# Decoder layer on 8 cores: the seam in two halves, earlier levels and gate input, third-layer weights prepared later, x1 added on TensorE, lags summed for both halves

### Which function is being tuned?

```python
def reference(x, ids, ctx, ...):             # x: 4 x 256 x 256, float32
    x = x + attn(layernorm(x), ...)          # state-space layer
    x = x + xattn(layernorm(x), ids, ctx)    # experts, chosen by token id
    x = x + ffn(layernorm(x), ...)           # routed linear attention
    return x

# attn: xBC = silu(causal_conv4(x @ W_in)); 64 heads of 8; dt = softplus(...)
#       y = sum over earlier tokens of (C_i . B_j) * decay_ij * dt_j * x_j + D * x_i
#       yz = y * silu(z); yz * rsqrt(mean(yz**2) + EPS) * norm_w @ W_out.T
# xattn: y = (silu(x @ Wg[e].T) * (x @ Wu[e].T)) @ Wd[e].T with e = expert_of(id); Wg = Wu = Wd = ctx
# ffn: x is transposed, so the sequence axis is the batch axis of length 4:
#      x = silu(x_prev * w0 + x * w1); q = silu(x @ Wq), k = x @ Wk, v = x @ Wv, g = x @ Wg
#      rotary q, k; r = argmax(softmax(v . router)), q scaled by score / count of equal r so far
#      o = tril(q . k where r is equal) @ v; out = (silu(g) * groupnorm(o)) @ Wout
```

### What does the change do?

- First layer, past products: instead of 16 matmuls of 32 columns in two groups, four of 448 columns, one for each sequence in its own 32 rows; ScalarE copies the result to `cb_rows`, TensorE transposes it twice and ScalarE copies it again.
- The matmul of z, the own transposes and the own C times B product stand ahead of the projection of unit 5, and z goes to bank 1. Levels 0 and 1 stand earlier, in banks 5 and 1. The seam is made in two halves of 256 channels rather than in 384 and 128.
- GpSimd prepares the third layer's weights after the second layer's `rs2`; before, it did so ahead of `w_heads` and the expert masks. The masks are now ahead of `w_heads`.
- x1 is added to the experts' sum by a matmul with the identity in the experts' bank; the third normalisation reads that bank, and ScalarE copies it to `x2`.
- Third layer: the counts are summed in another way; `v` is laid out for all lags, so that one multiplication covers all lags of a half, and each addition covers both halves. The numbers of `keep_warm` matmuls near them are smaller, and some banks are others.

```diff
-WARM_START, WARM_GATE, WARM_NORM, WARM_MASK, WARM_ROUTE, WARM_VALUES, WARM_HEADS = (11, 2, 2, 2), (2, 1), 8, 2, 6, 4, (3, 3)
+WARM_START, WARM_GATE, WARM_NORM, WARM_MASK, WARM_ROUTE, WARM_VALUES, WARM_HEADS = (11, 2, 2, 2), (2, 1), 8, 2, 6, (2, 4), (1, 2)
...
+        cb_rows = sb("cb_rows", PAST)
...
+        Z_BANK = 1
+        LEVEL_BANKS = (5, 1, 1)
+        SEAM_BANKS = (7, 2)
+        HALF_HID = HID // 2
         TOK_BANKS = (4, 0)
-        YZT_BANKS = (6, 0)
-        VAR_BANKS = (4, 6)
-        WARM_BANK = UNIT_BANKS[1]
+        YZT_BANKS = (5, 0)
+        X2_BANK, K_BANK, O3_BANK = 3, 2, 7
+        WEIGHT_BANKS, VAR_BANKS = (2, 1), (4, 0)
+        WARM_BANK = UNIT_BANKS[0]
...
-            pe.wait_ge(in_z, 16)
-            pe.wait_ge(hT_own_ready, B)
-            pe.wait_ge(own_taps, HALO * MX)
-            for kd in range(KD):
-                mm = pe.matmul(PS[:, 5, :], hT_own[:, kd, :], w_z[:, kd, :], start=(kd == 0), stop=(kd == KD - 1))
-            mm.then_inc(z_ps, 1)
-            past_channels(5)
-
-            def past_products(pair):
-
-                pe.wait_ge(xc_ready, pair * (MZ + 1) + 1)
-                if pair:
-                    pe.wait_ge(cb_past_sb, C)
-                else:
-                    pe.wait_ge(cb_own_sb, 1)
-                for b in range(2 * pair, 2 * pair + 2):
-                    for c in range(C):
-                        mm = pe.matmul(past_psum(c, b), xc[:, MB, b, c * P:c * P + ROWS[c]],
-                                       xc_own[:, MC, b * OWN:(b + 1) * OWN], start=True, stop=True)
+            def past_products():
+
+                pe.wait_ge(xc_ready, MZ + 2)
+                pe.wait_ge(cb_own_sb, 1)
+                for b in range(B):
+                    mm = pe.matmul(PS[b * OWN:(b + 1) * OWN, 3, 0:PAST], xc_own[:, MC, b * OWN:(b + 1) * OWN],
+                                   xc[:, MB, b, :], start=True, stop=True)
+                mm.then_inc(cb_rows_ps, 1)
+
+            def past_products_turned():
+
+                pe.wait_ge(cb_rows_sb, 1)
+                for c in range(C):
+                    mm = pe.transpose(past_psum(c), cb_rows[:, c * P:c * P + ROWS[c]], ident[:, :])
                 mm.then_inc(cb_past_ps, 1)
 
             def level(lv):
 
                 pe.wait_ge(cbm_ready, 1)
-                if lv == 0:
+                if lv == 1:
...
-                if lv == 1:
-                    pe.wait_ge(z_sb, 1)
...
-            def seam(done, bank, first_tile, tiles):
-
+            def seam(g):
+
+                pe.wait_ge(past_taps[HALO], len(UNITS) - 2 + g)
+                pe.wait_ge(past_src_ready, past_units(len(UNITS) - 2 + 2 * g))
+                pe.wait_ge(cb_past_sb, C)
                 for c in range(C):
-                    pe.wait_ge(past_src_ready, done)
                     for b in range(B):
-                        mm = pe.matmul(PS[b * OWN:(b + 1) * OWN, bank, 0:tiles * P], cb_past[0:ROWS[c], c * B + b, :],
-                                       past_src[0:ROWS[c], b // 2, c, b % 2, first_tile * P:(first_tile + tiles) * P],
+                        mm = pe.matmul(PS[b * OWN:(b + 1) * OWN, SEAM_BANKS[g], 0:HALF_HID], cb_past[0:ROWS[c], c * B + b, :],
+                                       past_src[0:ROWS[c], b // 2, c, b % 2, g * HALF_HID:(g + 1) * HALF_HID],
                                        start=(c == 0), stop=(c == C - 1))
                 mm.then_inc(seam_ps, 1)
 
 
+            pe.wait_ge(in_z, 16)
+            pe.wait_ge(hT_own_ready, B)
+            pe.wait_ge(ex_sb, 1)
+            for kd in range(KD):
+                mm = pe.matmul(PS[:, Z_BANK, :], hT_own[:, kd, :], w_z[:, kd, :], start=(kd == 0), stop=(kd == KD - 1))
+            mm.then_inc(z_ps, 1)
             pe.wait_ge(xc_own_ready, 2)
             for m in range(MZ):
                 mm = pe.transpose(PS[:, 4, m * P:(m + 1) * P], xc_own[:, m, :], ident[:, :])
             mm.then_inc(xs_own_ps, 1)
             pe.wait_ge(ex_sb, 2)
             pe.matmul(PS[:, 3, H:H + P], xc_own[:, MB, :], xc_own[:, MC, :], start=True, stop=True).then_inc(cb_own_ps, 1)
+            past_channels(5)
             past_by_token(1)
             past_channels(6)
             past_by_token(2)
             past_by_token(3)
             past_channels(7)
-            past_products(0)
             past_channels(8)
+            past_products()
             past_by_token(4)
             level(2)
             past_channels(9)
-            past_products(1)
+            past_products_turned()
             past_by_token(6)
+            level(0)
             past_by_token(7)
-            level(0)
+            level(1)
             past_by_token(8)
-            level(1)
             past_by_token(9)
-            pe.wait_ge(term_ready, 2)
-            pe.wait_ge(cb_past_sb, 2 * C)
-            seam(past_units(len(UNITS)) - 1, SEAM_BANKS[0], 0, MZ - 1)
-            seam(past_units(len(UNITS)), SEAM_BANKS[1], MZ - 1, 1)
+            seam(0)
+            seam(1)
...
-            keep_warm(WARM_MASK)
+            pe.matmul(PS[:, X2_BANK, 0:D], ident[:, :], x1[:, :], start=True, stop=False)
...
-                    mm = pe.matmul(PS[:, 3, 0:D], pm[:, e, m, :], experts_w[:, e, m, :],
-                                   start=(m == 0 and e == 0), stop=(m == KD - 1 and e == E - 1))
+                    mm = pe.matmul(PS[:, X2_BANK, 0:D], pm[:, e, m, :], experts_w[:, e, m, :],
+                                   start=False, stop=(m == KD - 1 and e == E - 1))
...
-            pe.wait_ge(v_sb, 1)
-            keep_warm(WARM_VALUES)
+            pe.wait_ge(v_sb, B)
+            keep_warm(WARM_VALUES[0])
 
 
             pe.wait_ge(in_heads, 32)
             pe.wait_ge(prod_ready, 1)
             for vd in range(KD):
-                pe.matmul(PS[:, 2 + vd, 0:NPAIR * OWN], heads_m[:, vd, :], prod[:, :, :].rearrange("p n t -> p (n t)"),
+                pe.matmul(PS[:, WEIGHT_BANKS[vd], 0:NPAIR * OWN], heads_m[:, vd, :], prod[:, :, :].rearrange("p n t -> p (n t)"),
...
-            act.wait_ge(w_past_ps, 1)
-            act.activation(w_past[:, :, :, :, :].rearrange("p a c b h -> p (c b) a h"),
-                           PS[:, 0, :].rearrange("p (i a h) -> p i a h", a=2, h=H), ACT.Copy).then_inc(w_past_ready, 1)
-            first_tap(4)
             for group in range(2):
                 act.wait_ge(own_taps, 3 * HALO * (group + 1))
                 mine = xc_own[:, 3 * group:3 * group + 3, :]
                 act.activation(mine, mine, ACT.Silu).then_inc(xc_own_ready, 1)
-
-            def copy_past_products(pair):
-                act.wait_ge(cb_past_ps, pair + 1)
+            first_tap(4)
+            act.wait_ge(w_past_ps, 1)
+            act.activation(w_past[:, :, :, :, :].rearrange("p a c b h -> p (c b) a h"),
+                           PS[:, 0, :].rearrange("p (i a h) -> p i a h", a=2, h=H), ACT.Copy).then_inc(w_past_ready, 1)
+
+            def copy_past_products():
+                act.wait_ge(cb_past_ps, 1)
                 for c in range(C):
-                    act.activation(cb_past[0:ROWS[c], c * B + 2 * pair:c * B + 2 * pair + 2, :],
-                                   past_psum(c, 2 * pair, 2).rearrange("p (b t) -> p b t", b=2), ACT.Copy)\
+                    act.activation(cb_past[0:ROWS[c], c * B:(c + 1) * B, :],
+                                   past_psum(c).rearrange("p (b t) -> p b t", b=B), ACT.Copy)\
                        .then_inc(cb_past_sb, 1)
 
-            unit_silu(0)
-            unit_silu(1)
             act.wait_ge(z_ps, 1)
-            act.activation(z[:, :], PS[:, 5, :], ACT.Silu).then_inc(z_sb, 1)
-            first_tap(5)
+            act.activation(z[:, :], PS[:, Z_BANK, :], ACT.Silu).then_inc(z_sb, 1)
             act.wait_ge(xs_own_ps, 1)
             act.activation(xs_own[:, :], PS[:, 4, :], ACT.Copy).then_inc(xs_own_sb, 1)
             act.wait_ge(cb_own_ps, 1)
             act.activation(cb_own[:, :], PS[:, 3, H:H + P], ACT.Copy).then_inc(cb_own_sb, 1)
+            unit_silu(0)
+            unit_silu(1)
...
-            copy_past_products(0)
             unit_silu(6)
             first_tap(8)
+            act.wait_ge(cb_rows_ps, 1)
+            act.activation(cb_rows[:, :], PS[:, 3, 0:PAST], ACT.Copy).then_inc(cb_rows_sb, 1)
             unit_silu(7)
             first_tap(9)
-            copy_past_products(1)
+            copy_past_products()
...
+            act.wait_ge(h3_ready, 1)
+            act.activation(x2[:, :], PS[:, X2_BANK, 0:D], ACT.Copy).then_inc(x2_ready, 1)
             act.wait_ge(pr_ps, 4)
-            act.activation(v[:, :, :], PS[:, 7, 0:DV].rearrange("p (k t) -> p k t", k=KD), ACT.Copy).then_inc(v_sb, 1)
+            for lag in range(B):
+                at, n = PAIR_AT[lag] * OWN, (B - lag) * OWN
+                act.activation(v[:, :, at:at + n], PS[:, 7, 0:DV].rearrange("p (k t) -> p k t", k=KD)[:, :, 0:n], ACT.Copy)\
+                   .then_inc(v_sb, 1)
...
-            pool.wait_ge(in_w3, 16)
```

(195 more changed lines are left out.)

### Where does the old version spend its time?

The page is one execution under the profiler, slowest core; times in us unless marked ns, Lnnn a source line. Parts: engine busy times, 40 slices in busy tenths (PEclk is TensorE's granted clock), DMA queues, the critical chain, the costliest instruction groups (busy, mean ns, idle before and its releaser), DMA issues.

```text
span 83.2 us, 1467 instructions; the slowest of 8 cores (82.8 to 83.2 us)
## 1 busy us (share of the span) xinstructions
PE 74.5 (89%) x528; PEld 55.5 (67%) x528; DVE 57.9 (70%) x157; ACT 36.4 (44%) x88; POOL 36.2 (44%) x59
## 2 busy tenths in 40 slices
PE   3978899999994999999999999986999969989970
PEld 3977777494561466675764447875998959976830
DVE  1256699699999959999999767056263545977530
ACT  6026559394882898755364404300110014372520
POOL 2001102198989849999999972220000020500300
PEclk9999999999999999999999999999999999999999
DMA  0969999999971000000000000000000000000001
GB/s 8 189 185 306 289 289 312 311 335 348 333 285 45 12 0 0 0 0 0 0 0 0 0 0 4 8 0 0 0 0 0 0 0 0 8 0 0 0 0 63
DMA packets 3463, 6.93 MB, mean 83 GB/s; under 512 B 512, under 2 KB 1664, under 8 KB 3328
## 3 DMA queue, kind: packets, MB, share of 16 engines
q1 hardware_dynamic: 3456, 6.84, 26.8%
HBM read 6.71 MB, written 0.13 MB: 82 GB/s over the span
## 4 chain that ended last, share of the span: by engine, by line
PE 46%; DVE 14%; POOL 13%; DMA 10%; SPq 7%; issue 4%; ACT 1%; DVEq 0%; ACTq 0%; POOLq 0%
DMA rows<-in_packed 10%; PE PS L374 9%; SPq L258 7%; PE PS L540 5%; PE PS L343 4%; PE PS L546 4%; PE PS L454 4%; POOL v_half L803 4%; PE PS L470 4%; PE PS L524 2%; PE PS L479 2%; DVE xc L948 2%; PE PS L425 2%; PE PS L438 2%; POOL v_part L792 2%
## 5 line engine op out<-in xcount | busy, mean ns | idle before, releaser
L948 DVE SCALAR_TENSOR_TENSOR xc<-PS,small,xc 128x446 f32<-128x446 f32 (+2 forms) x30 | 19.2, 672 | 1.4 <-ACT xc L601 1.1
L343 PE MATMUL PS<-before_own 128*128 128x128 f32 x116 | 17.1, 297 | 1.3 <-DVE before_own L896 1.3
L343 PEld LDWEIGHTS PS<-before_own 128*128 128x128 f32 x116 | 16.0, 211 | 1.7 <-DVE before_own L896 1.3
L374 PE MATMUL PS<-hT,w_x 128*128 128x448 f32 x32 | 13.6, 548 | 0.0
L374 PEld LDWEIGHTS PS<-hT,w_x 128*128 128x128 f32 x32 | 5.6, 190 | 4.1 <-issue 3.9
L655 ACT ACTIVATE xc<-xc 128x448 f32<-128x448 f32 x10 | 5.6, 582 | 6.0 <-DVE xc L948 6.0
L601 ACT ACTIVATE xc<-PS,small 128x448 f32<-128x448 f32 x10 | 6.3, 627 | 0.7 <-PE PS L374 0.6
L856 POOL TENSOR_TENSOR src<-xsd,ex_slot 128x512 f32<-128x512 f32 x6 | 6.3, 1086 | 0.0
L783 POOL COPY hT_own<-hT 128x64 f32<-128x64 f32 x4 | 0.9, 237 | 12.1 <-ACT hT L614 12.1
L1000 DVE TENSOR_TENSOR past_src<-PS,w_past 128x512 f32<-128x512 f32 x8 | 5.4, 680 | 0.3 <-PE PS L470 0.3
L454 PE MATMUL PS<-src,cbm 128*128 128x512 f32 x12 | 5.5, 592 | 0.0
(11 more groups left out here) (167 smaller groups left out, 140.9 us busy)
## 6 DMA issues: line engine op xcount, KB each, us to landing
x_all<-in_packed SPq DMA_DIRECT2D x4, 256.0 KB, 5.2
experts_w<-in_packed SPq DMA_DIRECT2D x1, 1024.0 KB, 12.2
w_x<-in_packed SPq DMA_DIRECT2D x1, 512.0 KB, 7.3
w_z<-in_packed SPq DMA_DIRECT2D x1, 512.0 KB, 8.5
w_out_sb<-in_packed SPq DMA_DIRECT2D x1, 512.0 KB, 10.4
w_qk<-in_packed SPq DMA_DIRECT2D x1, 512.0 KB, 11.7
cb_m<-in_packed SPq DMA_DIRECT2D x1, 448.0 KB, 9.3
rows<-in_packed SPq DMA_DIRECT2D x1, 288.0 KB, 8.7
```

What stands on the lines that cost most here:

```text
L343: pe.matmul(PS[:, WARM_BANK, 0:P], before_own[:, :], before_own[:, :], start=True, stop=True)
L374: mm = pe.matmul(unit_psum(n), w_x[:, M_AT[m], kd, :], hT[:, kd, 2 * pair:2 * pair + 2, 0:PAST], start=(kd == 0), stop=(kd == KD - 1))
L948: dve.scalar_tensor_tensor(mine[:, :, tap:], unit_psum(n)[:, :, 0:PAST - tap], conv_w[:, m, HALO - tap:TAPS - tap], mine[:, :, tap:], ALU. ...
```

### What were the times without the change?

| | |
|---|---|
| Time, median of 3 runs | 85.2 us (85.11 to 85.32) |
| Profiled execution, own time | 85.04 us |
| Span of its slowest core | 83.2 us (cores 82.8 to 83.2) |
| TensorE busy | 74.5 us (89%) |
| VectorE busy | 57.9 us (70%) |
| ScalarE busy | 36.4 us (44%) |
| GpSimd busy | 36.2 us (44%) |
| Share of the chain that ended last | PE 46%, DVE 14%, POOL 13%, DMA 10% |

### What happened to the run time?

Change in run time: -1.5%.

The changed kernel takes 83.87 us (median of 4 runs, 83.75 to 84.11) where the kernel before took 85.20 us beside it: a ratio of 0.9845, 95% interval 0.9823 to 0.9868, or 1.3 us less. The 85.20 us are the median of its three fast runs (85.11 to 85.32); a fourth ran in the chip's slow state and took 91.19 us. The profiled execution of the changed kernel took 84.11 us.

The account below looks back on a forecast made before the run. TensorE and VectorE were taken to bind together where the first layer changes, VectorE nearly full from 31.3 us. Sum: 85.2 - 1.3 - 0.44 - 0.2 = 83.25 us; predicted 83.3 us, range 82.5 to 84.3 us.

Parts of the forecast that it names:

- the first layer: First layer, TensorE and VectorE binding together: smaller gaps, with w_heads sooner, were to save 1.3 us.
- the addition of x1: End of the second layer: VectorE's addition leaves the chain, as TensorE adds x1 in the bank while waiting; 0.44 us saved.
- the counts: Third layer, counts of equal routes: one dependent step fewer, about 0.2 us saved.
- the lags: Third layer: summing both halves at once ends the second sooner but starts ScalarE's first-half squares and logarithms later; zero.
- half of the 0.91 us for unit 5 of the past channels: First layer: VectorE's 0.91 us wait for unit 5's first tap, only half won back, as z and own transposes precede it.
- most of the 0.97 us for the last level product: First layer: VectorE's 0.97 us wait for the last level product, mostly removed by putting levels and z ahead.
- The wait for `w_heads`: First layer: TensorE waits 1.22 us for w_heads behind GpSimd's preparation; moving that brings w_heads two or three us sooner.
- its new window: Second layer, GpSimd between rs2 and rs3: the 9.1 us preparation fits in about 9.8 us, 0.7 us to spare.
- seam and gate: End of the first layer: the seam's last half has more columns behind the last weighing; claimed to give nothing.

### Why was the prediction right in direction and range, and where its steps missed?

The prediction said 83.3 us, from 82.5 to 84.3 us, by 1.3 us in the first layer, 0.44 us for the addition of x1, 0.2 us for the counts and nothing for the lags (its sum comes to 83.26 us, not to the 83.25 us it gives). The kernel took 83.87 us against 85.20 us. The direction and the range held; of the 1.95 us forecast, 1.3 us came.

**The main cause of the 1.3 us is that GpSimd no longer prepares the third layer's weights ahead of the first layer's decay weights (`w_heads`).** With that move alone, the kernel before went from 85.33 to 84.44 us (ratio 0.9894, 0.9858 to 0.9931). With everything but that move it only came to 84.88 us (ratio 0.9952, 0.9918 to 0.9986), and with both the ratio is 0.9845. At VectorE's last weighing of past tokens in the first layer, the move alone is worth 1.17 us of the 1.38 us gained; everything else is worth 0.23 us there.

**The first layer, forecast 1.3 us, measured 1.38 us, by another sum.** The prediction took it from two waits of VectorE, half of the 0.91 us for unit 5 of the past channels and most of the 0.97 us for the last level product. The wait for `w_heads` was a real cause: with `w_heads` merely put in the middle of the preparation, the gap at unit 5 fell from 0.91 to 0.18 us, the last weighing came 0.57 us earlier and the kernel took 84.53 us (ratio 0.9927). In the changed kernel that gap is still 0.74 us, so unit 5 gave 0.17 us and not half of 0.91 us. The prediction had named the reason, that z and the own transposes now stand ahead of unit 5, and sized it too small; z alone was not moved in any run, but with the whole new order and the old place of the preparation the gap was 1.61 us. The gap of 0.97 us is down to 0.10 us, and that is the new order's doing: it was still 0.97 us with the preparation moved alone, and 0.04 us with all but that move. Smaller waits, 0.30 us ahead of one weighing among them, give another 0.45 us.

Two terms were not in the sum. The taps of the own tokens end 0.35 us earlier (0.43 us with the preparation moved alone), because the preparation had held up VectorE's two instructions for dt beside it (0.96 and 0.83 us on the slowest core, now 0.69 and 0.49 us). And `coef`, a 64-column instruction, takes 1.18 us rather than 0.57 us, because in the new order it starts together with one of GpSimd's source products. With `coef` one instruction later it took 0.58 us, and the last weighing ended 0.27 us earlier still. In all, VectorE's own taps gave 0.35 us, its idle time from there to the last weighing fell from 2.37 to 0.88 us, and its busy time there grew by 0.45 us, which makes the 1.38 us but for rounding. That the forecast of 1.3 us came so close is in part luck: its two waits gave 1.04 us, and the terms it left out came to 0.35 us between them.

**The preparation fits in its new window, as forecast, but it is not free there.** The prediction had 9.1 us of work in a window of 9.8 us behind the second layer's `rs2`; it took 8.3 us, with 1.94 us to spare. The failing step was to ask only whether GpSimd has the time, and not what VectorE does meanwhile: the cost to VectorE stood at nothing. The second normalisation went from 0.41 to 0.69 us, the first two multiplications by the experts' masks from 0.76 to 1.50 us, and the second layer gave 0.40 us back (0.28 us up to the normalised values, 0.12 us up to the experts' sum). When the preparation was made to wait for the normalised values, the normalisation took 0.41 us again and the kernel 83.47 us, ratio 0.9774 (0.9744 to 0.9803).

The Trainium skill, "SBUF — State Buffer", section "Who interferes with whom", says that VectorE and GpSimd share a pair of SBUF ports, given to one whole instruction at a time, which a VectorE instruction needs if it has two SBUF inputs or runs in a two-port mode. The traces agree: what grew here reads SBUF alone (`coef`, the normalisation from 0.41 to 0.69 us, the mask products `pm`), while the four mask products `hm`, which read one input from PSUM, took 1.42 us with the preparation beside them and without.

**The addition of x1**, forecast at 0.44 us, is now made by TensorE and won 0.46 us up to the third layer's statistics. But the third normalisation now reads PSUM and takes 0.54 us where it took 0.41 us from SBUF (0.54 us in each of the five kernels that read it from PSUM, 0.41 us in the three others), and 0.15 us were lost up to the convolution; 0.31 us remain. The mis-sized step is to count an addition as saved and not price its reader's new source.

**The counts** of equal routes, forecast at 0.2 us, won 0.30 us up to the reciprocal. Behind it 0.17 us was lost, most of it by the score (0.28 to 0.43 us), which again runs beside an operation of GpSimd's (71.11 to 71.57 us on the slowest core, the score 71.28 to 71.71 us). No run moved that operation, so its part in the loss is argued and not shown.

**The lags** were taken as neutral: the sums of both halves at once would end sooner, and ScalarE's squares and logarithms start later. Both happened, but not in balance. The sums end 0.5 us sooner and what follows them takes 0.66 us longer, so the stretch from the first weighing of v to the last addition grew from 5.18 to 5.35 us. With the lags summed as before in the changed kernel the stretch was 5.18 us again, but the time did not move beyond its interval (ratio 0.9847, 0.9812 to 0.9881), so of the time itself this stays open.

In sum: 1.38 - 0.06 (seam and gate) - 0.40 + 0.46 - 0.15 + 0.30 - 0.17 + 0.02 - 0.17 = 1.21 us in the medians of the traces, of one execution each; the times, of the slowest core, give 1.3 us. The forecast of 1.95 us is larger than the traces' sum by 0.74 us: 0.95 us were given back behind the last weighing, none of which stood in the sum, and its three terms and a remainder of 0.02 us brought 0.2 us more than forecast.

### What carries over to other kernels?

When work moves to GpSimd's idle time, look at what VectorE does then: a GpSimd operation that started a moment before one of VectorE's critical instructions, or together with it, made that instruction 0.28 us (the normalisation) and 0.6 us (`coef`) longer here, and a wait or a swap of two instructions took that away. Let long filler work begin behind the critical VectorE instruction that the same semaphore releases, and not beside it: that brought the kernel from a ratio of 0.9845 to 0.9774. And before a merge of several small steps into wide ones, follow the next engine: ScalarE's first square ran beside VectorE's sums before, and stands behind them now.

### What did the runs show of the hardware that was not expected?

A 64-column instruction of VectorE (`coef`) took from 0.51 to 1.19 us by its phase against GpSimd's row of products, of which one started each 1.03 us, and ended some 0.08 us behind the end of a product in every kernel traced and on every core. The profile shows the delay as a longer instruction and not as idle time ahead of it. The delay goes both ways: GpSimd's addition of 256 columns took 1.05 us beside VectorE's two instructions for dt (slowest core of the kernel before) and 0.72 us in the changed kernel. A normalisation of 128x256 float32 took 0.41 us from SBUF and 0.54 us from PSUM.
